# Pair attention: projections and values as one-bank items, items placed at other steps

### What is the reference?

```python
def _L1_attn_ref(x, Wq, Wk, Wv, Wo):      # x (2, 1024, 128), NH, DH = 16, 64
    q = split_heads(x @ Wq)
    k = split_heads(x @ Wk)
    v = split_heads(x @ Wv)
    scores = jnp.einsum('bhqd,bhkd->bhqk', q, k) * scale
    scores = jnp.where(causal_mask, -jnp.inf, scores)
    attn = jax.nn.softmax(scores, axis=-1)
    ...
    o = jnp.einsum('bhqk,bhkd->bhqd', attn, v)
    return o.transpose(0, 2, 1, 3).reshape(b, t, NH * DH) @ Wo
```

### What was edited?

The two projections and the values, each of which filled both banks, become two items of one bank each (18 items in all). An item waits for the reading of the last item that used one of its own banks; in addition a max item waits for the four high copies of q and k, and a turn for the maxima it transposes. ScalarE and VectorE copy and subtract 512 columns at a time, twice as often. The items stand elsewhere: both halves of q in step 0 and of k in step 1, the first max item at the end of step 1 rather than in the middle of step 2, turn 0 in step 6 rather than 4, the values in step 11 rather than 7, turn 1 at the end of step 11 rather than its start. On TensorE an output piece now comes ahead of an item that stands first in the same step. The semaphore thresholds follow the new count of items. The masks stay where they were, on VectorE.

```diff
@@ -1185,16 +1185,20 @@
     diagonal = [st for st, (half, t) in enumerate(steps) if t >= half * HT]
 
 
-    items = [("project", "q"), ("project", "k"),
-             ("max", (0, 0), (1, 0)), ("max", (2, 0)), ("max", (3, 0)), ("turn", 0),
-             ("max", (4, 0)), ("max", (5, 0)), ("max", (6, 0)), ("max", (7, 0)), ("values",),
-             ("max", (4, 1), (5, 1)), ("max", (6, 1)), ("max", (7, 1)), ("turn", 1)]
+    items = [("project", "q", 0), ("project", "q", 1), ("project", "k", 0), ("project", "k", 1),
+             ("max", (0, 0), (1, 0)), ("max", (2, 0)), ("max", (3, 0)), ("max", (4, 0)), ("max", (5, 0)),
+             ("turn", 0), ("max", (6, 0)), ("max", (7, 0)), ("max", (4, 1), (5, 1)), ("max", (6, 1)), ("max", (7, 1)),
+             ("values", 0), ("values", 1), ("turn", 1)]
     NI = len(items)
     splits = [n for n, (kind, *_) in enumerate(items) if kind in ("project", "values")]
+    banks = [(0, 1) if kind == "max" else (1 - of[-1],) if kind == "project" else (of[0],) if kind == "values" else (0,)
+             for kind, *of in items]
+    last_use = [max(m - NI if m >= n else m for m in range(NI) if set(banks[m]) & set(banks[n])) for n in range(NI)]
     turn_at = [items.index(("turn", half)) for half in range(2)]
-    first_in = {0: 0, 1: 1, 4: 5, 7: 10, 11: 14}
-    amid = {2: 2, 3: 4, 4: 6, 5: 7, 6: 9, 8: 11, 9: 12}
-    at_end = {2: 3, 5: 8, 9: 13}
+    first_in = {0: (0, 1), 1: (2, 3), 6: (9,), 11: (15, 16)}
+    amid = {4: (7,), 5: (8,), 6: (10,), 7: (11,), 8: (12,), 9: (13,)}
+    at_end = {1: (4,), 2: (5,), 3: (6,), 9: (14,), 11: (17,)}
+    assert sorted(n for slot in (first_in, amid, at_end) for here in slot.values() for n in here) == list(range(NI))
 
 
     pieces = [(0, 0, (0, 1, 2)), (1, 1, (3, 4, 5)), (1, 1, (6, 7))]
...
@@ -1309,23 +1313,24 @@
                 kind, *of = items[n]
                 if n == 0 and b == 0:
                     pe.wait_ge(w_in, 16 * (i + 1))
-                pe.wait_ge(trial_read, 1 + u * NI + n)
+                pe.wait_ge(trial_read, NI + u * NI + last_use[n] + 1)
                 if kind == "project":
                     at = 0 if of[0] == "q" else 2 * W
-                    for part in range(2):
-                        first = b * SEQ + part * GRP
-                        ins = nc.tensor.matmul(pm[:, part, :], w[:, at:at + 2 * W], c.xnT[:, first:first + GRP], start=True, stop=True)
+                    first = b * SEQ + of[1] * GRP
+                    ins = nc.tensor.matmul(pm[:, banks[n][0], :], w[:, at:at + 2 * W], c.xnT[:, first:first + GRP], start=True, stop=True)
                 elif kind == "values":
-                    for t in range(KT):
-                        first = b * SEQ + t * P
-                        ins = nc.tensor.matmul(pm[:, t // HT, t % HT * P:(t % HT + 1) * P], c.xnT[:, first:first + P],
+                    for t in range(HT):
+                        first = b * SEQ + of[0] * GRP + t * P
+                        ins = nc.tensor.matmul(pm[:, banks[n][0], t * P:(t + 1) * P], c.xnT[:, first:first + P],
                                                wv[:, bass.ds(i * P, P)], start=True, stop=True)
                 elif kind == "max":
+                    pe.wait_ge(hi_done, u * len(splits) + 4)
                     for t, _, lo, hi, at in parts_of(n):
                         for g in range(2):
                             ins = nc.tensor.matmul(pm[:, g, at:at + hi - lo], q_hi[b][head_rows(g), t * P:(t + 1) * P],
                                                    k_hi[b][head_rows(g), lo:hi], start=True, stop=True)
                 else:
+                    pe.wait_ge(trial_read, NI + u * NI + n - (0 if of[0] == 0 else 2))
                     most = neg_max[of[0]][:, :, :].rearrange("p g n -> p (g n)")
                     ins = nc.tensor.matmul(pm[0:W + HT, 0, 0:P], most[:, 0:W + HT], c.ident[:, :], start=True, stop=True)
                 ins.then_inc(trial, 1)
...
@@ -1335,7 +1340,7 @@
                 u = 2 * i + b
                 half, t = steps[n]
                 if n in (0, H0):
-                    pe.wait_ge(trial_read, 1 + u * NI + turn_at[half] + 1)
+                    pe.wait_ge(trial_read, NI + u * NI + turn_at[half] + 1)
                 pe.wait_ge(exp_done, 1 + u * NS + n)
                 lo, keys = first_query(n), slice(t * P, (t + 1) * P)
                 queries = slice(half * GRP + lo, (half + 1) * GRP)
...
@@ -1380,19 +1385,19 @@
 
             def unit(i, b, before, after):
                 for n in range(NS):
-                    if after and n in first_in:
-                        item(*after, first_in[n])
                     for piece in pieces_at((i, b), before, n):
                         put_out(*piece)
+                    for m in first_in.get(n, ()) if after else ():
+                        item(*after, m)
                     score(i, b, n)
-                    if after and n in amid:
-                        item(*after, amid[n])
+                    for m in amid.get(n, ()) if after else ():
+                        item(*after, m)
                     if n >= LAG:
                         weigh(i, b, n - LAG)
                     elif before:
                         weigh(*before, NS - LAG + n)
-                    if after and n in at_end:
-                        item(*after, at_end[n])
+                    for m in at_end.get(n, ()) if after else ():
+                        item(*after, m)
 
             pe.wait_ge(consts_in, CONSTS)
             pe.wait_ge(filled, FILLS)
...
@@ -1407,7 +1412,7 @@
         @block.scalar
         def _(act):
 
-            for n, (sem, free) in enumerate(((exp_done, 1), (weighed, E_RING), (trial_read, 1), (out_copied[0], 1),
+            for n, (sem, free) in enumerate(((exp_done, 1), (weighed, E_RING), (trial_read, NI), (out_copied[0], 1),
                                              (spread, 2), (bank_read[0], 1), (bank_read[1], 1), (summed, 1))):
                 nc.scalar.activation(mark[:, n:n + 1], c.ident[0:1, 0:1], ACT.Copy).then_inc(sem, free)
 
...
@@ -1415,12 +1420,13 @@
 
                 kind, *of = items[n]
                 act.wait_ge(trial, (2 * i + b) * NI + n + 1)
+                got = pm[:, banks[n][0], :]
                 if kind == "project":
                     hi = (q_hi if of[0] == "q" else k_hi)[b]
-                    nc.scalar.activation(hi[:, :].rearrange("p (x n) -> p x n", n=GRP), pm[:, :, :], ACT.Copy).then_inc(hi_done, 1)
+                    nc.scalar.activation(hi[:, of[1] * GRP:(of[1] + 1) * GRP], got, ACT.Copy).then_inc(hi_done, 1)
                 else:
-                    got = pm[:, :, :].rearrange("p x (t g d) -> p (x t) g d", g=2, d=W)
-                    nc.scalar.activation(v_hi[b][:, :, :, 0:W], got, ACT.Copy).then_inc(hi_done, 1)
+                    tiles = slice(of[0] * HT, (of[0] + 1) * HT)
+                    nc.scalar.activation(v_hi[b][:, tiles, :, 0:W], got.rearrange("p (t g d) -> p t g d", g=2, d=W), ACT.Copy).then_inc(hi_done, 1)
 
             def copy_out(i, b, half):
 
...
@@ -1445,8 +1451,9 @@
                         copy_out(i, b, 0)
                     if before and n == late_copy:
                         copy_out(*before, 1)
-                    if after and n in first_in and first_in[n] in splits:
-                        split(*after, first_in[n])
+                    for m in first_in.get(n, ()) if after else ():
+                        if m in splits:
+                            split(*after, m)
                     act.wait_ge(weighed, u * NS + n + 1)
                     act.wait_ge(scored, u * NS + n + 1)
                     lo, slot = first_query(n), n % E_RING
...
@@ -1494,13 +1501,14 @@
                 kind, *of = items[n]
                 if kind == "project":
                     hi, lo = (q_hi[b], q_lo[b]) if of[0] == "q" else (k_hi[b], k_lo[b])
+                    cols = slice(of[1] * GRP, (of[1] + 1) * GRP)
                     dve.wait_ge(hi_done, u * len(splits) + splits.index(n) + 1)
-                    ins = nc.vector.tensor_tensor(lo[:, :].rearrange("p (x n) -> p x n", n=GRP), pm[:, :, :],
-                                                  hi[:, :].bitcast(F32).rearrange("p (x n) -> p x n", n=GRP), ALU.subtract)
+                    ins = nc.vector.tensor_tensor(lo[:, cols], pm[:, banks[n][0], :], hi[:, cols].bitcast(F32), ALU.subtract)
                 elif kind == "values":
-                    got = pm[:, :, :].rearrange("p x (t g d) -> p (x t) g d", g=2, d=W)
+                    got = pm[:, banks[n][0], :].rearrange("p (t g d) -> p t g d", g=2, d=W)
+                    tiles = slice(of[0] * HT, (of[0] + 1) * HT)
                     dve.wait_ge(hi_done, u * len(splits) + splits.index(n) + 1)
-                    ins = nc.vector.tensor_tensor(v_lo[b][:, :, :, 0:W], got, v_hi[b][:, :, :, 0:W].bitcast(F32), ALU.subtract)
```

(16 more changed lines are left out.)

### Where does the old version spend its time?

How to read it: one execution, slowest core, us unless ns; L and a number is a source line. 1 busy time by engine, 2 the same in 40 slices (tenths; PEclk the granted TensorE clock), 3 DMA queues, 4 the chain that set the end, 5 groups by cost and what they waited for, 6 DMA issues and landing times. The chain is left out here.

```text
span 2371.0 us, 37933 instructions
## 1 busy us (share of the span) xinstructions
PE 1956.3 (83%) x11582; PEld 1194.2 (50%) x11585; DVE 1664.7 (70%) x3475; ACT 1128.3 (48%) x2051; POOL 769.7 (32%) x500
## 2 busy tenths in 40 slices
PE   5699999378998998899942457999988489999998
PEld 3267777245665665565621233444436334443676
DVE  5879999456665665665579866777638577774898
ACT  1055555135455555455522212666654236666554
POOL 0356777135455454455510020000005200000575
PEclk9899999679999999999966775999998669999999
DMA  1066665100000000000000014010104311110664
GB/s 40 0 140 146 146 147 124 25 3 3 1 2 2 0 2 2 0 2 0 1 10 0 0 52 110 15 28 19 21 15 93 119 27 28 27 27 2 146 144 107
DMA packets 56433, 105.26 MB, mean 44 GB/s; under 512 B 10132, under 2 KB 38452, under 8 KB 49192
## 3 DMA queue, kind: packets, MB, share of 16 engines
q1 hardware_dynamic: 55640, 103.57, 19.0%
q10 hardware_dynamic: 720, 0.79, 0.1%
HBM read 89.70 MB, written 14.55 MB: 44 GB/s over the span
## 5 line engine op out<-in xcount | busy, mean ns | idle before, releaser
L1301 POOL TENSOR_TENSOR a_e_lo_sb<-a_e_sb,a_e_hi_sb 128x1024 fp32r<-128x1024 f32 x192 | 358.6, 1875 | 390.4 <-ACT a_e_hi_sb L1439 387.2
L2066 DVE TENSOR_REDUCE a_neg_max_sb<-a_pm 128x1 f32<-128x512 f32 (+3 forms) x768 | 382.1, 551 | 100.7 <-PE a_pm L1843 65.6
L1994 ACT ACTIVATE a_e_sb<-a_ps 128x512 f32<-128x512 f32 (+3 forms) x784 | 344.1, 495 | 221.2 <-PE a_ps L1882 123.3
L989 POOL TENSOR_TENSOR e_hidden_sb<-e_prod_sb,e_share_sb 128x512 f32<-128x512 f32 x224 | 337.1, 1525 | 157.4 <-DVE e_prod_sb L953 140.4
L1841 PE MATMUL a_pm<-a_k_sb,a_q_sb 96*128 96x512 bf16 (+3 forms) x768 | 256.2, 351 | 26.1 <-DMA a_k_sb<-a_k_parts 21.9
L1453 ACT ACTIVATE a_e_sb<-a_ps 128x1024 f32<-128x1024 f32 x192 | 156.0, 813 | 250.1 <-PE a_ps L1349 249.9
L962 DVE TENSOR_TENSOR e_hid_lo_sb<-e_hidden_sb,e_hid_hi_sb 128x512 fp32r<-128x512 f32 x224 | 268.3, 1200 | 0.2
L1879 PE MATMUL a_ps<-a_q_sb,a_k_sb 97*128 97x512 bf16 (+3 forms) x768 | 246.2, 333 | 6.2 <-ACT a_e_sb L1994 5.7
L915 ACT ACTIVATE e_silu_sb<-e_pg 128x512 f32<-128x512 f32 x224 | 134.2, 599 | 197.1 <-PE e_pu L845 197.0
L1800 POOL COPY a_vv_sb<-a_v_sb 128x288 f32 (+1 forms) x16 | 7.2, 456 | 550.3 <-PE a_po L1910 479.2
L953 DVE TENSOR_TENSOR e_prod_sb<-e_pu,e_silu_sb 128x512 f32<-128x512 f32 x224 | 153.5, 685 | 26.3 <-ACT e_silu_sb L915 26.2
(11 more groups left out here) (330 smaller groups left out, 4014.9 us busy)
## 6 DMA issues: line engine op xcount, KB each, us to landing
e_share_sb<-e_shares SPq DMA_DIRECT2D x112, 512.0 KB, 6.2
e_gu_sb<-in_e_w SPq DMA_DIRECT2D x56, 128.0 KB, 5.5
a_q_parts<-a_q_part_sb SPq DMA_DIRECT2D x24, 256.0 KB, 3.3
a_q_sb<-a_q_parts SPq DMA_DIRECT2D x64, 96.0 KB, 3.0
e_dn_sb<-in_e_w SPq DMA_DIRECT2D x56, 64.0 KB, 6.1
a_k_parts<-a_k_part_sb SPq DMA_DIRECT2D x12, 256.2 KB, 4.0
a_k_sb<-a_k_parts SPq DMA_DIRECT2D x32, 96.1 KB, 3.2
a_k_parts<-a_k_part_sb SPq DMA_DIRECT2D x12, 256.0 KB, 3.8
```

The costliest lines, as they stand in the source:

```text
L989: nc.gpsimd.tensor_tensor(hidden[:, g, :], prod[g % 2][:, :], share[par][:, columns(g)], ALU.mult).then_inc(hidden_done, 1)
L1301: nc.gpsimd.tensor_tensor(e_lo[slot][:, :, lo:], e[slot][:, :, lo:], e_hi[slot][:, :, lo:].bitcast(F32), ALU.subtract).then_inc(e_split, 1)
L1994: nc.scalar.activation(e[st % E_RING][:, g, lo:], ps[n % RING][:, lo:], ACT.Exp, scale=scale).then_inc(exp_done, 1)
L2066: nc.vector.tensor_reduce(out=dst, in_=bank[:, 0:hi], op=ALU.max, axis=AX.X, negate=True).then_inc(trial_read, 1)
```

### How long did it take before?

| what | value |
|---|---|
| time, median of 3 runs | 2369.37 us (2367.62 to 2376.68) |
| the profiled execution's own time | 2372.56 us |
| its span in the profile | 2371.0 us |
| mean granted TensorE clock, whole span | 0.904 of full speed |
| PE / DVE / ACT / POOL busy, whole span | 83% / 70% / 48% / 32% |
| from 440 to 1200 us: PE / DVE / ACT / POOL busy | 654.39 / 440.59 / 376.27 / 362.60 us |
| ACT copy of one 1024-column item (lines 1420 and 1423), mean | 1027 ns |
| DVE subtraction of one such item (lines 1498 and 1503), mean | 1225 ns |

### Faster or slower?

The kernel now needs 2.2% less time.

The changed kernel takes 2318.44 us (median of 4 runs, 2316.02 to 2321.01) where the kernel before took 2371.49 us beside it. The ratio is 0.9775, with a 95% interval of 0.9752 to 0.9798: 53 us less.

What follows compares the result with a forecast made beforehand. TensorE was taken to bound the stage, with waits for VectorE to remove: 16.7 + 21 - 8 = 30 us, plus 7 us of clock, so 2369 - 37 = 2332 us, with 2302 to 2364 us eight times in ten.

Steps and rivals of the forecast that it cites:

- TensorE bounds the stage and its waits for VectorE are what can go: TensorE busy 224.57 of 250 us; matmuls wait for VectorE's reading of the item before, 70.6 us, 4.4 a unit.
- So the 16.7 us go: Waits before the values, moved from step 7 to step 11, where no item has run since step 9: 16.7 us saved.
- About half of the 42.4 us go: Waits before max items: the first leaves step 2, so two items no longer run in a row before step 3; 21 us saved.
- The 11.5 us stay: The third part of TensorE's 70.6 us of waits for VectorE's reading: 11.5 us, expected to remain.
- 8 us of new waits: Turn 0 and a max item share step 6, and step 7 has a max item too: 8 us added.
- The clock, 7 us given back: TensorE's mean grant is 0.96, 28 us lost over some 700 us; fewer pauses give back a quarter, 7 us.
- The way to the other side: Steps 11 and 0: ScalarE's copies delay exponentials, 3.3 us new waits a unit against 2.3 saved, 2385 us; slower, chance 0.10.

### Why was the prediction right, and where it was off?

The forecast was faster, 2332 us (2302 to 2364); the kernel took 2318.44 us, 53 us less than before, where 37 had been forecast. Direction and the main mechanism hold; the sizes of several terms don't, one cause was misjudged, and one sum came out by luck. In what follows a unit is the work on one pair of heads and one sequence, of which there are 16; its 12 steps also carry the items, the pieces of work that prepare the next unit. A spell is a stretch in which TensorE's clock is at 1.2 GHz.

- **Main cause.** The places of the items make most of the gain. With the new places alone, on the old two-bank items, the kernel took 2337.6 us beside 2369.0 (ratio 0.9859, 31 us less); with the one-bank items alone, at the old places, 2364.4 us (0.9978, 5 us less). About 15 us more come only when both are there. The new places alone pay mainly through the clock: a unit at full clock fell only from 43.0 to 42.4 us, about 10 us in 15 units, and some 22 us are spells that no longer came. The one-bank items on top of them bring a unit at full clock from 42.4 to 40.1 us, 33 us in 15 units, but some 18 us of that went into spells that came back.
- **TensorE bounds the stage and its waits for VectorE are what can go: right.** Over 15 units the listed waits fell from 65.6 to 34.2 us, 31 us; 30 had been forecast. That the sum fits so well is luck: more waits went than forecast (54 us against 38) and more came (23 us against 8). The two waits that the prediction reads from one unit, 1.49 us before a max item (a product whose row maxima VectorE takes) and 1.08 us before the values, stand in two neighbouring units; every unit has both, so nothing hangs on it.
- **"So the 16.7 us go" (the waits before the values, which move to step 11): right for the change as a whole, wrong as a term of its own.** In the changed kernel no such wait is left. But with this move alone, on two-bank items, the kernel took 2385.2 us, half a per cent more than before: q now waits up to 1.32 us for VectorE's reading of turn 1 (the transpose of the second half's maxima), and turn 1 0.25 us for the values' subtraction, 1.57 us a unit. In the changed kernel q's first half takes the bank that turn 1 leaves free, and neither wait is left. With the banks of q swapped a wait of 0.78 us a unit was there. So about half of the cost goes with the half-size copies and subtractions and half with the free bank; the kernel with the swapped banks still took no longer than the changed one (2322.3 us, ratio 0.9768 against 0.9775), because fewer spells came.
- **"About half of the 42.4 us go" (the waits for maxima): they fell more, and were replaced.** Over 15 units they fell from 39.6 to 10.6 us, 29 us. Of the 1.5 us in step 3, though, only 0.5 are a gain, because 1.0 us of waiting for GpSimd's low part, which had been hidden behind them, came out: 15 us in all. The trace of the kernel before showed it in its last unit, which prepares no other: there TensorE waited 1.32 us for GpSimd in step 3.
- **"The 11.5 us stay" (waits for the reading of the left-over maxima) and "8 us of new waits" of the same kind in steps 6 and 7: neither as said.** The 7.6 us of them that fell into the middle part went, no wait of this kind came in steps 6 and 7, and waits for an exponential rose from 1.0 to 7.2 us.
- **The clock, 7 us given back: about right in size for the whole change (4 us), but treated as a side term where it is a main one.** In the changed kernel the spells cost 15 x (41.13 - 40.1) = 15 us of 15 units, where before they cost 15 x (44.28 - 43.0) = 19 us. The runs show what was at stake. With the max items of the first half moved alone, a unit at full clock stayed at 42.8 us against 43.0, and the kernel still took 17 us less, nearly all of it from the spells that no longer came. In the changed kernel, which leaves 1.0 us of waiting for GpSimd in step 3, spells came in 7 of the 14 units behind the first: with GpSimd's first operation of a unit halved, that wait was gone, the grant was 1.00 and the kernel took 2284.9 us. The prediction tied the clock to fewer pauses; what it had no term for is that a pause left standing in step 3 keeps the spells.
- **Missing from the sum: the first unit.** Its items are prepared with nothing to overlap, so their chain of matmul, copy and subtraction is laid bare; it fell from 45.7 to 36.9 us, 8.8 us. The one-bank items at the old places brought it to 40.0 us, at the same granted clock as before, 0.54. The other 3.1 us came with a granted clock of 0.63; with the banks of q swapped it was 0.54 again, and the first unit 40.2 us. The last unit took 3.0 us more, which is chance as far as is known: it has the same wait of 1.32 us for GpSimd before and after, and only after does a spell follow (granted clock 0.97 and 0.89).
- **Missing from the sum: what the list of matmul waits doesn't show.** Of the 47 us in 15 units, 31 are listed waits and 4 clock; some 12 us are left, 0.8 us a unit. A unit at full clock less its listed waits is 38.8 us before, 38.7 with the places alone, and 38.0 us after. The waits of the weight loads are a possible cause: for the maxima they fall from 54.9 to 27.2 us, and q's or k's weights, loaded behind the subtraction of q, waited 7.2 us before and don't appear after, though 10.4 us behind the reading of turn 1 are new. A matmul would then start late by its weight load without an idle time of its own. That was not tested by itself, and the cause of the 0.8 us stays open.
- **The way to the other side** was a pile of values, turn 1 and q at the unit's boundary that holds up the exponentials. With the values moved alone, on two-bank items, the pile did cost: a unit at full clock took 44.2 us against 43.0. But TensorE waited there for VectorE (19.3 us for turn 1's reading, 6.2 us for the values' subtraction), not for an exponential. In the kernel with all the new places the same pile is there, and it is 31 us faster all the same, mainly through the clock.

### What carries over to other kernels?

When a wait of a stage is taken away, look at what was ready late behind it: here 1.0 of 1.5 us were taken over by GpSimd's result at once. The place to look was the last unit of the kernel before, where no item stood in front of that wait and it showed with 1.32 us. Price a wait on TensorE by its length and by the half-clock spell behind it; one wait of 1 us cost 2 us a unit here, and the same 4 us of waits with none over 0.4 us in step 3 gave 17 us. Such a price is an average over units: whether a spell comes behind a given wait could not be foretold from its length. And a buffer's banks are worth splitting only where the order of work uses them apart: the split alone gave 5 us, the move of the values alone lost 12 to 16, and the places with the split gave some 20 us more than the places without it.

### What did the runs show of the hardware?

The spells at 1.2 GHz begin at short waits. In the kernel before, 13 of the 14 units between the first and the last have one, and 12 of these begin at the end of the 1.5 us of idle time in step 3 or right behind it; the 7 of the changed kernel begin behind the 1.0 us there. With no wait over 0.4 us near step 3 (the max items moved alone, or GpSimd's first operation halved) none came in these units. The length of the wait doesn't settle it: after a wait of 1.03 us a spell came in about half of the units of the changed kernel and in 1 of 14 with the banks of q swapped, and with the values moved alone 8 of 14 units kept the full clock with a wait of 1.5 us in step 3. Nor do all waits count alike: with the new places alone q waits 1.32 us at the boundary of every unit, and no spell came there. What decides isn't shown. The Trainium skill, "TensorE: Matmul & The Clock Gate", section "What's actually happening", names only two levels, 1.2 and 2.4 GHz, and activity that releases the throttle; the traces agree with the two levels, by pairs of 512 columns that take 0.62 and 1.05 us.

VectorE's mask of a diagonal tile takes 0.42 us in most places and 2.10 us in step 2 of the changed kernel. Of the 128 masks there, the 75 that begin while GpSimd isn't making a low part take at most 0.43 us, and the 53 that begin while it is take 0.42 to 2.13 us. These are the timelines of the two engines:

```profile
610.84 2.10 DVE L1538 SCALAR_TENSOR_TENSOR a_e_sb<-a_e_sb,a_keep_sb 128x256 f32<-128x256 f32 x1
```

```profile
610.29 5.75 POOL L1305 TENSOR_TENSOR a_e_lo_sb<-a_e_sb,a_e_hi_sb 128x1024 fp32r<-128x1024 f32 x3 [3.50 <-ACT a_e_hi_sb L1445]
```

The mask ends at 612.9 us, about when GpSimd's first operation of that line ends (the second starts at 612.6 us). The Trainium skill, "SBUF — State Buffer", section "Who interferes with whom", says that the two engines share a pair of SBUF ports under an exclusive lock, and that a VectorE instruction with two inputs in SBUF contends with a GpSimd instruction that reads SBUF. The mask has two such inputs, and its time agrees with that. So does the kernel in which GpSimd's first operation of a unit is halved, where the same mask takes 1.02 us:

```profile
612.98 1.02 DVE L1540 SCALAR_TENSOR_TENSOR a_e_sb<-a_e_sb,a_keep_sb 128x256 f32<-128x256 f32 x1
```
